# A two-layer graph network on one core: node tiles dealt to gather groups in turn, a reordered prologue, row selection in blocks

## The chip, the cores and the metric

One core of one Trainium2 chip. The metric is the device time of one execution in microseconds (us). The kernel before takes 1111.01 us, the median of 3 runs (1110.2 to 1111.8).

## What is computed

3125 nodes with 48 features, 103125 edges sorted by their destination `dst`, each with a source `src` and 48 edge features. Two layers, each on a normalised and rectified copy h of the node table:

```python
h = jnp.maximum(_layernorm(x), 0.0)
m = relu(h[src] + edge_attr)                         # layer 0
x = x + (1.0 + eps[0]) * h + segment_sum(m, dst)
h = jnp.maximum(_layernorm(x), 0.0)                  # layer 1
e = (h[dst] - h[src]) @ theta_w.T + theta_b + (h @ phi_w.T + phi_b)[src]
x = x + segment_max(e, dst)                          # 0 where a node has no edge
```

Layer 1 is done with two per-node tables: the part of e that depends on `src` is one table, gathered per edge like h in layer 0; the part that depends on `dst` is added after the maximum.

## The kernel before, in words

**Tiling.** The edges are laid out as 128 partitions with 806 edges each (COLS). A chunk is 31 columns (T), so a layer has 26 chunks (CHUNKS). The nodes are 25 tiles (A) of 128.

**Two ways to gather a row of the table.** Of the 31 edge columns of a chunk, 16 (Q) are gathered by TensorE and 15 (G) by GpSimd.
- GpSimd (L427) issues one indirect DMA for each column, reading `table_d` in DRAM by the indices in `src_i`: 390 in a layer. It starts once the table's stores have landed (L456). It may run two chunks ahead of VectorE (L422) or, in layer 1, of ScalarE (L424).
- TensorE (L1050) multiplies a one-hot matrix of the keys with the table `parts`. The 25 tiles are 5 groups (H) of 5 (Z). A key selects the group and the row in the tile: the one-hot of group h compares the keys with `level[h]`, and the product has the 5 tiles of the group side by side, 240 columns. `masks` then pick one of the five on VectorE (`pick`, L802). Before, group h holds the tiles 5h to 5h+4; the key is the group times 128 plus the node mod 128, found by integer shifts and a multiplication by 13 (L743 to L747), and the masks come from the tile's place in its group (L846 to L857). The table is split in two parts (a rounded value and the rest, SPLITS), so a chunk is 4 PSUM groups (j) x 5 one-hots x 4 columns x 2 parts = 160 matmuls.

**Who makes the one-hots.** Of the 5 of each chunk VectorE makes 3 (L758, DH) and ScalarE 2 (L501 and L506). They are made a chunk ahead.

**The loop.** In a chunk of layer 0 VectorE picks the 4 PSUM groups and adds the edge features, adds the 15 gathered columns to them (`add_gathered`, L827), and announces the sum. ScalarE then fills `msg` with the rectified and transposed sum (L547), VectorE runs a segmented scan over it (L765), and ScalarE unpacks the states to `rows` (L537), which SyncE stores to `scan_d`. After a layer the last edge of each node is gathered from `scan_d` (L468).

**Row selection.** To know the last edge of each node, TensorE looks up, after each chunk of layer 0 but the first, the row that holds the nodes of one tile (`find_row`, L1033 and L1034), with `rowsel`, which ScalarE makes once in chunk 0 (`select_rows`, L602 to L606, 3 blocks of 11, 11 and 3 tiles). It stands between the second one-hot of chunk 1 and the `msg` of chunk 0 on ScalarE.

**The prologue.** SyncE's queue loads the transposed sources (`cols_i`), x in two groups of 15 and 10 tiles, and `src`; stores the keys once they are made; loads `dst`; loads the keys of chunks 0 and 1, broadcast to all partitions (L298); stores the table's two groups when VectorE has them ready (L307); then loads edge features (L311). VectorE makes the keys, normalises the first group (sum L713, centring L715, squares L716, their sum L717, reciprocal L721, scaling L723), then the second; between these the rest of the first group's split is taken (L727). ScalarE does the two roots (L482) and the casts to `parts` (L488). Then come `same` (L844), the masks, and the spans (L865 to L870). Every order here is written out by hand; on each engine the instructions run in program order.

Of the kernel before, what the change touches and what calls it, by code (L numbers as in the profile page):

```python
# [19 lines left out]
def gnn_two_layer_kernel(nc, x, src, src_cols, dst, edge_attr, eps, theta_t, theta_b, phi_t, phi_b, out):  # L20
# [28 lines left out]
    assert A == Z * H and Z * D <= SLOT and 13 * (A - 1) >> 6 == H - 1  # L49
# [16 lines left out]
    HALF = COLS // 2  # L66
    assert A < CHUNKS
# [4 lines left out]
    with ExitStack() as ctx:  # L72
# [20 lines left out]
        parts = sb("parts", [P, H, SPLITS, Z * D], F32R)  # L93
# [61 lines left out]
        edges_in = sem("edges_in")  # L155
# [20 lines left out]
        consts_ready = sem("consts_ready")  # L176
        squares_ready = sem("squares_ready")
# [66 lines left out]

        def of_tiles(n, a, b):

            if a % Z == 0 and b % Z == 0:
                return parts[:, a // Z:b // Z, n, :]
            return parts[:, a // Z, n, a % Z * D:(a % Z + b - a) * D]

        def side_by_side(tile, a, b):
            if a % Z == 0 and b % Z == 0:
                return tile[:, a:b, :].rearrange("p (h z) f -> p h (z f)", z=Z)
            return tile[:, a:b, :].rearrange("p a f -> p (a f)")
# [9 lines left out]
        low_i, high_i = as_int(msg), as_int(state[1])  # L264
# [11 lines left out]
        block_i, group_i = (as_int(v)[:, 0:CHUNKS * Q].rearrange("p (k q) -> p k q", q=Q) for v in (msg, state[1]))  # L276

        @block.sync
        def _(sp):
# [7 lines left out]
            def load_edges(tile, v):  # L287
                head = v[0:(P - 1) * COLS].rearrange("(p t) -> p t", p=P - 1)
                sp.dma_start(tile[:, 0:LAST], full_cols(v)).then_inc(edges_in, 16)
                sp.dma_start(tile[0:P - 1, LAST:COLS], head[:, LAST:COLS]).then_inc(edges_in, 16)  # L290

            load_edges(src_i, src)
# [22 lines left out]
            store_table(0, hid, *FIRST[1], 2)  # L315
            for s in range(2):
                load_attr(s, s)
# [73 lines left out]
        def _(pool):  # L391
# [62 lines left out]
            pool.wait_ge(edges_in, 64)  # L454
# [19 lines left out]
        def _(act):  # L474
# [9 lines left out]

            def cast_part(L, g, n, tile, a, b):
                if n:
                    act.wait_ge(rest_ready[L][n - 1], g + 1)
                nc.scalar.copy(of_tiles(n, a, b), side_by_side(tile if n == 0 else atab, a, b)).then_inc(part_cast[L][n], 1)  # L488
# [660 lines left out]
```

## Time and profile before

| | |
|---|---|
| median of 3 runs | 1111.01 us |
| the profiled execution, its time | 1108.91 us |
| its span, first to last instruction | 1106.9 us |
| granted TensorE clock, mean of the span | 0.946 |
| busy: TensorE, VectorE, ScalarE, GpSimd | 1000.3, 960.1, 807.3, 798.9 us |
| layer 0's gathers on GpSimd | 22.0 to 509.2 us |
| layer 1's first gather on GpSimd | 569.5 us |

PE is TensorE, PEld its weight loads, DVE VectorE, ACT ScalarE, POOL GpSimd, SP SyncE, and a q behind one of them its queue. A row of the timeline has start, duration, engine, line, operation, output and input, and in brackets how long the engine was idle before and what ended that. A row of a group has busy us and mean ns, then idle us before it.

### The profile page before, as it was taken

What the parts mean: (1) busy time and instruction counts of PE and PEld (TensorE: products, weight loads), DVE (VectorE), ACT (ScalarE), POOL (GpSimd) and SP (SyncE); (2) the same over time, 40 slices, a digit from 0 to 9 for tenths busy, and PEclk for the clock granted to TensorE, in tenths of its full rate; (3) what the DMA queues carried; (4) which work ended last, traced back from release to release, by engine and by line L of the source; (5) the groups of instructions that cost most, each with busy time, mean ns of one, the idle gap of its engine ahead of it and who ended that gap; (6) DMA issues with size and microseconds to landing.
All of it is one profiled execution on the core that took longest, in us unless ns stands there. A gap on an engine that the chain in (4) does not pass through costs nothing.

```text
span 1106.9 us, 22701 instructions
## 1 busy us (share of the span) xinstructions
PE 1000.3 (90%) x8580; PEld 990.8 (90%) x8580; DVE 960.1 (87%) x1401; ACT 807.3 (73%) x630; POOL 798.9 (72%) x861
## 2 busy tenths in 40 slices
PE   1999999999999999994689999999999999999940
PEld 1999999999999999994689999999999999999940
DVE  8899999999999999987758989988998989889742
ACT  4889898988888988885255777767787778768620
POOL 5777777777777777774747777777777777777745
PEclk9999999999999999997569999998999999999955
DMA  7153534353444353542122333333333333323222
GB/s 193 40 168 99 164 103 159 103 159 110 152 110 152 101 160 95 162 117 65 24 48 68 86 94 85 94 85 94 85 94 85 94 85 94 85 79 81 74 46 32
DMA packets 73291, 111.41 MB, mean 101 GB/s; under 512 B 29138, under 2 KB 62770, under 8 KB 73264
## 3 DMA queue, kind: packets, MB, share of 16 engines
q1 hardware_dynamic: 46512, 90.64, 23.5%
q0 software_dynamic: 26752, 20.45, 13.1%
q8 instruction: 12, 0.20, 0.1%
q14 instruction: 15, 0.12, 0.0%
HBM read 69.37 MB, written 41.65 MB: 100 GB/s over the span
## 4 chain that ended last, share of the span: by engine, by line
POOL 37%; PE 35%; issue 16%; ACT 6%; DVE 4%; DMA 1%; POOLq 0%; ACTq 0%; DVEq 0%
PE banks L1050 34%; POOL attr L427 33%; POOL val L468 4%; ACT gap L501 2%; ACT onehot L506 2%; DVE state L765 1%; ACT msg L547 1%; PE banks L1034 1%; DMA val<-scan_d,end_i 0%; DVE onehot L758 0%; DVE banks L802 0%; ACT rows L604 0%; ACT rows L602 0%; ACT banks L554 0%; ACT signed L495 0%
## 5 line engine op out<-in xcount | busy, mean ns | idle before, releaser
L1050 PE MATMUL banks<-parts,onehot 128*128 128x240 f32 x8320 | 958.6, 278 | 36.3 <-DVE onehot L758 22.5
L1050 PEld LDWEIGHTS banks<-parts,onehot 128*128 128x128 f32 x8320 | 952.1, 191 | 39.7 <-issue 19.3
L427 POOL DMA_INDIRECT attr<-table_d,src_i x390 | 368.1, 944 | 130.6 <-issue 118.5
L427 POOL DMA_INDIRECT gat<-table_d,src_i x390 | 368.7, 945 | 129.1 <-issue 118.5
L758 DVE TENSOR_SCALAR onehot<-keyraw,level 128x2052 fp32r<-128x2052 f16 x156 | 365.6, 2344 | 9.0 <-DVE attr L815 6.6
L537 ACT COPY rows<-state 128x1488 f32<-128x1488 f32 (+1 forms) x52 | 152.7, 2937 | 126.2 <-DVE state L765 117.0
L802 DVE COPY_PREDICATED banks<-mine,banks 128x384 f32<-128x384 uint8 (+1 forms) x416 | 189.7, 456 | 28.6 <-PE banks L1050 15.0
L547 ACT ACTIVATE msg<-attr 128x1488 f32<-128x1488 f32 (+1 forms) x52 | 154.1, 2963 | 79.1 <-DMA attr<-table_d,src_i 59.5
L501 ACT ACTIVATE gap<-keyraw,below 128x2052 f16<-128x2052 f16 x104 | 208.6, 2006 | 1.7
L506 ACT ACTIVATE onehot<-gap 128x2052 fp32r<-128x2052 f16 x104 | 199.4, 1918 | 1.7
L765 DVE TENSOR_TENSOR_SCAN state<-banks,msg 128x512 f32<-128x512 f32 (+1 forms) x156 | 178.3, 1198 | 1.8
L802 DVE COPY_PREDICATED attr<-mine,banks 128x192 f32<-128x192 uint8 x208 | 78.7, 378 | 7.2
L468 POOL DMA_INDIRECT val<-scan_d,end_i x50 | 48.9, 979 | 38.2 <-issue 25.9
L815 DVE TENSOR_TENSOR attr<-banks,attr 128x192 f32<-128x192 f32 x104 | 37.1, 357 | 3.6
L817 DVE COPY attr<-banks 128x192 f32<-128x192 f32 x104 | 37.1, 357 | 3.6
L771 DVE COPY msg<-state 128x48 f32<-128x48 f32 x50 | 12.3, 247 | 31.0 <-ACT msg L547 31.0
L541 ACT ACTIVATE banks<-same 128x496 f32 (+2 forms) x52 | 30.4, 585 | 0.1
L495 ACT ACTIVATE signed<-banks,node 128x403 bf16<-128x403 f32 x50 | 30.0, 600 | 0.0
L827 DVE TENSOR_TENSOR attr<-banks,gat 128x720 f32<-128x720 f32 (+2 forms) x27 | 23.6, 873 | 4.2 <-DMA gat<-table_d,src_i 3.7
L482 ACT ACTIVATE nstat<-nstat,ln_eps 128x5 f32<-128x5 f32 (+4 forms) x8 | 2.4, 300 | 33.0 <-DVE nstat L717 33.0
L1080 PE MATMUL banks<-carry,fixsel 128*128 128x49 f32 x100 | 21.8, 414 | 0.6 <-DVE carry L963 0.6
L1080 PEld LDWEIGHTS banks<-carry,fixsel 128*128 128x128 f32 x100 | 21.5, 332 | 0.9 <-DVE carry L963 0.9
(144 smaller groups left out, 234.4 us busy)
## 6 DMA issues: line engine op xcount, KB each, us to landing
scan_d<-rows SPq DMA_DIRECT2D x50, 744.0 KB, 3.4
keyraw<-key_d SPq DMA_DIRECT2D x52, 513.0 KB
attr<-in_edge_attr_dram SPq DMA_DIRECT2D x24, 744.0 KB, 4.5
gat<-table_d,src_i POOLq DMA_INDIRECT x390
attr<-table_d,src_i POOLq DMA_INDIRECT x390, 2.5
scan_d<-rows SPq DMA_DIRECT2D x2, 600.0 KB
val<-scan_d,end_i POOLq DMA_INDIRECT x50, 2.5
attr<-in_edge_attr_dram SPq DMA_DIRECT2D x1, 651.0 KB, 4.8
```

Source lines behind the costliest of these rows:

```text
L427: nc.gpsimd.indirect_dma_start(out=to[:, t, :], out_offset=None, in_=table_d[L].ap(), in_offset=bass.IndirectOffsetOnAxis(ap=src_i[:, of:o ...
L468: nc.gpsimd.indirect_dma_start(out=val[:, a, :], out_offset=None, in_=scan_d[L].ap(), in_offset=bass.IndirectOffsetOnAxis(ap=end_i[:, a:a ...
L501: nc.scalar.activation(gap[:].rearrange("p (r c) -> p r c", r=KROWS), keys_of(s), ACT.Abs, bias=below[:, h:h + 1]).then_inc(gap_made, 1)
L506: nc.scalar.activation(onehot[s][:, h, :], gap[:], ACT.Relu, bias=1.0, scale=-1.0).then_inc(onehot_act[L], 1)
L537: nc.scalar.copy(rows[s][:, t0:t1, :], tile[:, :, 1:t1 - t0 + 1].rearrange("p f t -> p t f")).then_inc(unpacked[L], 1)
L547: nc.scalar.activation(to[:, :, 1:t1 - t0 + 1].rearrange("p f t -> p t f"), attr[s][:, t0:t1, :], ACT.Relu if L == 0 else ACT.Copy).then_i ...
L758: nc.vector.tensor_scalar(onehot[s][:, h, :], keys_of(s), level[:, h:h + 1], None, ALU.is_equal).then_inc(onehot_dve[L], 1)
L765: nc.vector.tensor_tensor_scan(to[:, n * w:(n + 1) * w], keep_part, msg_part[:, n * w:(n + 1) * w], 0.0, *scan_ops(L)).then_inc(scanned[L], 1)
L802: return nc.vector.copy_predicated(to, mine[s][:, bit, q0:q0 + n].unsqueeze(2).to_broadcast([P, n, width * D]), ps[:, 0:n, a * D:b * D])
L815: nc.vector.tensor_tensor(own, ps[:, 0:n, 0:D], own, ALU.add).then_inc(psum_read[0], 1)
L1050: last_one = nc.tensor.matmul(ps_gat[j % 2][:, o, 0:Z * D], onehot[s][:, h, q * P:(q + 1) * P], parts[:, h, n, :], start=(h == 0 and o % 2 ...
L1080: last_one = nc.tensor.matmul(ps_fix[:, a // FB, o:o + D + 1], fixsel[:, a * P:(a + 1) * P], carry[:], start=True, stop=True)
```

## The change

- Node tile a now belongs to group a mod 5. The key is the node mod 640, by three float operations. `parts` is laid out by part, tile, feature; a matmul reads `parts[:, n, h:A:H, :]`, five runs of 48 values with a step of five tiles, where it read 240 values in a row. TensorE waits for the whole table ahead of its first matmul in each layer. The masks come from comparisons of `src` with multiples of 640, 4 operations for 9.
- The two groups' normalisation is interleaved on VectorE; the squares are ScalarE's; the rests are taken later.
- SyncE's queue: the key load of chunk 0, the two table stores, then `dst`, then the key load of chunk 1. The odd columns of `src` and `dst` come in two transfers each (112 and 15 partitions) where one moved 127. Waits on `src` and on `dst` are separate.
- `masks` ahead of `same` on VectorE.
- `select_rows` in blocks: the first block stays ahead of the `msg` of chunk 0, the other two come after it. TensorE's chunks 1 to 4 are unrolled, so that they wait for one block only.

```diff
@@ tiles in parts, and the loads @@
-        parts = sb("parts", [P, H, SPLITS, Z * D], F32R)
+        parts = sb("parts", [P, SPLITS, A, D], F32R)
...
-            load_edges(src_i, src)
+            def load_edges(tile, v, landed):
+                head = v[0:(P - 1) * COLS].rearrange("(p t) -> p t", p=P - 1)
+                sp.dma_start(tile[:, 0:LAST], full_cols(v)).then_inc(landed, 16)
+                for p0, p1 in ((0, EVEN), (EVEN, P - 1)):
+                    sp.dma_start(tile[p0:p1, LAST:COLS], head[p0:p1, LAST:COLS]).then_inc(landed, 16)
+
+            load_edges(src_i, src, src_in)
             sp.wait_ge(keys_made, 1)
             sp.dma_start(key_d.ap().rearrange("(q c) -> q c", q=P), keys).then_inc(key_out, 16)
...
-            load_edges(dst_i, dst)
             sp.wait_ge(key_out, 16)
-            for s in range(2):
-                load_key(0, s, s)
+            load_key(0, 0, 0)
...
             store_table(0, hid, *FIRST[0], 1)
             store_table(0, hid, *FIRST[1], 2)
+            load_edges(dst_i, dst, dst_in)
+            load_key(0, 1, 1)
@@ GpSimd @@
-            pool.wait_ge(edges_in, 64)
+            pool.wait_ge(src_in, 48)
@@ ScalarE, prologue @@
+            def square(n, a, b):
+                act.wait_ge(centred, n)
+                nc.scalar.activation(hid[:, a:b, :], cen[:, a:b, :], ACT.Square).then_inc(squared, 1)
...
-            root(1, *FIRST[0])
+            for g in range(2):
+                square(g + 1, *FIRST[g])
+            for g in range(2):
+                root(g + 1, *FIRST[g])
             act.wait_ge(consts_ready, 1)
-            act.wait_ge(table_ready[0], 1)
-            cast_part(0, 0, 0, hid, *FIRST[0])
-            root(2, *FIRST[1])
-            cast_part(0, 0, 1, hid, *FIRST[0])
-            for n, h in enumerate(range(DH, H)):
-                find_gap(0, n, 0, 0, h)
+            for g in range(2):
+                act.wait_ge(table_ready[0], g + 1)
+                cast_part(0, g, 0, hid, *FIRST[g])
+            find_gap(0, 0, 0, 0, DH)
+            for g in range(2):
+                cast_part(0, g, 1, hid, *FIRST[g])
+            close_gap(0, 0, DH)
+            for n, h in enumerate(range(DH + 1, H)):
+                act.wait_ge(onehot_act[0], n + 1)
+                find_gap(0, n + 1, 0, 0, h)
                 close_gap(0, 0, h)
-                if h == DH:
-                    act.wait_ge(table_ready[0], 2)
-                    cast_part(0, 1, 0, hid, *FIRST[1])
-                act.wait_ge(onehot_act[0], n + 1)
-            cast_part(0, 1, 1, hid, *FIRST[1])
+            act.wait_ge(onehot_act[0], AH)
@@ ScalarE, chunk @@
                 if L == 0 and first:
-                    select_rows()
+                    select_rows(0, 1)
                 picks_done(L, k, s, r)
                 fill_msg(L, msg, s)
...
+                if L == 0 and first:
+                    select_rows(1, BLOCKS)
@@ VectorE @@
-            step(nc.vector.tensor_scalar(high_i, cols_i, 7, None, ALU.logical_shift_right))
-            step(nc.vector.tensor_scalar(high_i, high_i, 13.0, None, ALU.mult))
-            nc.vector.tensor_scalar(low_i, cols_i, P - 1, None, ALU.bitwise_and)
-            step(nc.vector.tensor_scalar(high_i, high_i, 6, 7, ALU.logical_shift_right, ALU.logical_shift_left))
-            nc.vector.tensor_tensor(keys, high_i, low_i, ALU.add).then_inc(keys_made, 1)
-            dve.wait_ge(x_in[0], 16)
-            layernorm_relu(1, *FIRST[0]).then_inc(table_ready[0], 1)
-            dve.wait_ge(x_in[1], 32)
-            layernorm_relu(2, *FIRST[1], lambda: take_rest(0, 0, hid, *FIRST[0])).then_inc(table_ready[0], 1)
+            KEYS, ROUND = float(H * P), 1.5 * 2 ** 23
+            step(nc.vector.tensor_scalar(quotient, cols_i, 1.0 / KEYS, 0.5 / KEYS - 0.5, ALU.mult, ALU.add))
+            step(nc.vector.tensor_scalar(quotient, quotient, ROUND, -ROUND, ALU.add, ALU.add))
+            nc.vector.scalar_tensor_tensor(keys, quotient, -KEYS, cols_i, ALU.mult, ALU.add).then_inc(keys_made, 1)
+            for g in range(2):
+                dve.wait_ge(x_in[g], 16 * (g + 1))
+                centre(g + 1, *FIRST[g])
+            for g in range(2):
+                sum_squares(g + 1, *FIRST[g])
+            for g in range(2):
+                scale(g + 1, *FIRST[g])
...
             onehot_of(0, 0, 0, 0, [0])
-            take_rest(0, 1, hid, *FIRST[1])
+            for g in range(2):
+                take_rest(0, g, hid, *FIRST[g])
             onehot_of(0, 0, 0, 0, range(1, DH))
...
+            dve.wait_ge(src_in, 48)
+            step(nc.vector.tensor_scalar(upper, src_pe, 2 * KEYS, 2 * KEYS, ALU.is_ge, ALU.mult))
+            nc.vector.tensor_scalar(bits[0], src_pe, 2 * KEYS, None, ALU.is_ge)
+            nc.vector.tensor_scalar(bits[2], src_pe, 4 * KEYS, None, ALU.is_ge)
+            nc.vector.scalar_tensor_tensor(bits[1], upper, KEYS, src_pe, ALU.add, ALU.is_le).then_inc(masks_made, 1)
+            dve.wait_ge(dst_in, 48)
@@ TensorE @@
-                        if j == 0 and first:
-                            pe.wait_ge(part_cast[L][SPLITS - 1], parts_until(L, h))
+                        if j == 0 and first and h == 0:
+                            pe.wait_ge(part_cast[L][SPLITS - 1], len((FIRST, NODES)[L]))
...
-                                    ps_gat[j % 2][:, o, 0:Z * D], onehot[s][:, h, q * P:(q + 1) * P], parts[:, h, n, :],
+                                    ps_gat[j % 2][:, o, 0:Z * D], onehot[s][:, h, q * P:(q + 1) * P], parts[:, n, h:A:H, :],
...
                 gather_chunk(L, 0, 0, True)
-                with pe.Fori(0, PAIRS - 1) as i:
+                for k in range(1, 5):
+                    gather_chunk(L, k, k % 2, blocks=1)
+                with pe.Fori(2, PAIRS - 1) as i:
                     for d in range(2):
                         gather_chunk(L, 2 * i + 1 + d, 1 - d)
```

In the new functions `centre` is the sum and the centring, `sum_squares` the sum of the squares, `scale` the reciprocal and the scaling, each with the operations and shapes of before.

## Rows read from the trace of the kernel before

**Rows 1.** The page: the chain that ended last, shares of the span by line

```profile
PE banks L1050 34%; POOL attr L427 33%; POOL val L468 4%; ACT gap L501 2%; ACT onehot L506 2%; DVE state L765 1%; ACT msg L547 1%; PE banks L1034 1%; DMA val<-scan_d,end_i 0%; DVE onehot L758 0%; DVE banks L802 0%; ACT rows L604 0%; ACT rows L602 0%; ACT banks L554 0%; ACT signed L495 0%
```

**Rows 2.** The page: TensorE's matmuls, layer 0's gathers on GpSimd, VectorE's one-hots

```profile
L1050 PE MATMUL banks<-parts,onehot 128*128 128x240 f32 x8320 | 958.6, 278 | 36.3 <-DVE onehot L758 22.5
...
L427 POOL DMA_INDIRECT gat<-table_d,src_i x390 | 368.7, 945 | 129.1 <-issue 118.5
L758 DVE TENSOR_SCALAR onehot<-keyraw,level 128x2052 fp32r<-128x2052 f16 x156 | 365.6, 2344 | 9.0 <-DVE attr L815 6.6
```

**Rows 3.** Timeline: the first gather of layer 0 on GpSimd

```profile
22.01 1.06 POOL L427 DMA_INDIRECT gat<-table_d,src_i  x1 [10.58 <-DMA table_d<-hid]
```

**Rows 4.** Waits from 370 to 515 us: waiting, released by: us, times, longest

```profile
DVE attr L827 <- DMA gat<-table_d,src_i: 2.8, 5, 0.7
```

**Rows 5.** Timeline of TensorE alone: early, middle and end of layer 0

```profile
66.23 0.34 PE L1034 MATMUL banks<-dst_c,rowsel 128*128 128x403 f16 x1
...
102.93 0.34 PE L1034 MATMUL banks<-dst_c,rowsel 128*128 128x403 f16 x1
...
438.58 5.64 PE L1050 MATMUL banks<-parts,onehot 128*128 128x240 f32 x48 [0.50 <-ACT onehot L506]
...
509.07 0.34 PE L1034 MATMUL banks<-dst_c,rowsel 128*128 128x403 f16 x1
```

**Rows 6.** Timeline: the keys, and the normalisation of both groups

```profile
3.94 0.74 DVE L743 TENSOR_SCALAR state<-rows 128x806 int32<-128x806 int32 x1
...
6.47 1.00 DVE L747 TENSOR_TENSOR rows<-state,msg 128x806 f16<-128x806 int32 x1
...
8.31 0.91 DVE L715 SCALAR_TENSOR_TENSOR cen<-nstat,xin 128x720 f32<-128x720 f32 x1
...
11.14 0.31 ACT L482 ACTIVATE nstat<-nstat,ln_eps 128x15 f32<-128x15 f32 x1 [8.57 <-DVE nstat L717]
...
11.77 0.91 DVE L723 SCALAR_TENSOR_TENSOR hid<-cen,nstat 128x720 f32<-128x720 f32 x1
...
12.77 0.79 ACT L488 CAST parts<-hid 128x720 fp32r<-128x720 f32 x1 [1.32 <-DVE hid L723]
...
16.29 0.66 DVE L723 SCALAR_TENSOR_TENSOR hid<-cen,nstat 128x480 f32<-128x480 f32 x1
```

**Rows 7.** DMA, 0 to 36 us: issues, KB each, us to landing

```profile
keyraw<-key_d SPq DMA_DIRECT2D x3, 513.0 KB
...
table_d<-hid SPq DMA_DIRECT2D x1, 360.0 KB, 7.2
table_d<-hid SPq DMA_DIRECT2D x1, 240.0 KB, 4.2
```

**Rows 8.** DMA from 17 to 19 us: packets

```profile
DMA packets 1923, 0.38 MB, mean 190 GB/s; under 512 B 1910, under 2 KB 1923, under 8 KB 1923
```

**Rows 9.** DMA from 545 to 548 us: a store of layer 1's table, us to landing

```profile
table_d<-cen SPq DMA_DIRECT2D x1, 120.0 KB, 2.1
```

**Rows 10.** Timeline: chunks 0 and 1 on ScalarE

```profile
31.84 2.01 ACT L501 ACTIVATE gap<-keyraw,below 128x2052 f16<-128x2052 f16 x1
...
40.90 1.45 ACT L602 ACTIVATE rows<-fixsel,span 128x1408 f32<-128x1408 f32 x1
...
51.66 2.96 ACT L547 ACTIVATE msg<-attr 128x1488 f32<-128x1488 f32 x1
...
58.59 2.79 ACT L537 COPY rows<-state 128x1488 f32<-128x1488 f32 x1 [2.08 <-DVE state L765]
...
67.09 1.92 ACT L506 ACTIVATE onehot<-gap 128x2052 fp32r<-128x2052 f16 x1
```

**Rows 11.** Timeline: the start of layer 1 on ScalarE

```profile
567.91 0.60 ACT L488 CAST parts<-val 128x192 fp32r<-128x192 f32 x2
...
591.98 2.96 ACT L547 ACTIVATE msg<-attr 128x1488 f32<-128x1488 f32 x1 [15.01 <-DMA attr<-table_d,src_i]
```

**Rows 12.** The page: ScalarE's unpacking of the states

```profile
L537 ACT COPY rows<-state 128x1488 f32<-128x1488 f32 (+1 forms) x52 | 152.7, 2937 | 126.2 <-DVE state L765 117.0
```

More of the change, by code:

```diff
@@ L48, in gnn_two_layer_kernel @@
     QW = KROWS * KROW
-    assert A == Z * H and Z * D <= SLOT and 13 * (A - 1) >> 6 == H - 1
+    assert A == Z * H and Z * D <= SLOT
     DH = 3
@@ L66, in gnn_two_layer_kernel @@
     HALF = COLS // 2
+    BLOCK = T * D // P
+    BLOCKS = -(-A // BLOCK)
+    assert BLOCK >= 4
     assert A < CHUNKS
@@ L243, in node_rows, with flat_tiles @@
             return v[0:(A - 1) * P, :].rearrange("(a b) f -> b a f", b=P)
+        def flat_tiles(tile, a, b):
+            return tile[:, a:b, :].rearrange("p a f -> p (a f)")
         def of_tiles(n, a, b):
[L247 to L254, printed above, removed]
+            return flat_tiles(parts[:, n, :, :], a, b)
         def by_time(flat, n):
@@ L275, in keys_of @@
             return keyraw[s][:, :, 0:KROW]
-        block_i, group_i = (as_int(v)[:, 0:CHUNKS * Q].rearrange("p (k q) -> p k q", q=Q) for v in (msg, state[1]))
+        upper = as_int(state[1])[:, 0:CHUNKS * Q].rearrange("p (k q) -> p k q", q=Q)
         @block.sync
@@ L591, in chunk, with select_rows @@
                     count_row(k - 1, 1)
-            def select_rows():
+                if L == 0 and first:
+                    select_rows(1, BLOCKS)
+            def select_rows(n0, n1):
                 act.wait_ge(span_ready, 1)
                 act.wait_ge(numbers_done, 1)
-                most = T * D // P
-                for n, a in enumerate(range(0, A, most)):
-                    b = min(a + most, A)
+                for n in range(n0, n1):
+                    a, b = n * BLOCK, min((n + 1) * BLOCK, A)
                     cut = slice(a * P, b * P)
@@ L708, in over_features, with layernorm_relu @@
                 return v.unsqueeze(2).to_broadcast([P, n, D])
-            def layernorm_relu(n, a, b, between=None):
+            def layernorm_relu(n, a, b):
                 x_, c, h = xin[:, a:b, :], cen[:, a:b, :], hid[:, a:b, :]
@@ L717, in layernorm_relu @@
                 nc.vector.tensor_reduce(squares, h, AX_X, ALU.add).then_inc(squares_ready, 1)
-                if between:
-                    between()
                 dve.wait_ge(std_ready, n)
@@ L1027, in _, with find_row @@
         def _(pe):
-            def find_row(k, half):
-                pe.wait_ge(rowsel_ready, 1)
+            def find_row(k, half, blocks):
+                pe.wait_ge(rowsel_ready, blocks)
                 pe.wait_ge(row_read, 2 * k + half + 1)
@@ L1034, in find_row, with gather_chunk @@
                 nc.tensor.matmul(ps_row[:, 0:HALF], sel, dst_c[:, cols], start=True, stop=True).then_inc(row_mm, 1)
-            def gather_chunk(L, k, s, first=False):
+            def gather_chunk(L, k, s, first=False, blocks=BLOCKS):
                 for j in range(NS):
@@ L1055, in gather_chunk @@
                     if L == 0 and not first and j in (1, NS - 1):
-                        find_row(k - 1, int(j > 1))
-            def parts_until(L, h):
-                return sum(a < (h + 1) * Z for a, _ in (FIRST, NODES)[L])
+                        find_row(k - 1, int(j > 1), blocks)
             def layer(L):
                 gather_chunk(L, 0, 0, True)
-                with pe.Fori(0, PAIRS - 1) as i:
+                for k in range(1, 5):
+                    gather_chunk(L, k, k % 2, blocks=1)
+                with pe.Fori(2, PAIRS - 1) as i:
                     for d in range(2):
```

45 lines of the change are left out of this document (24 added, 21 removed).

## The prediction

> **What bounds the kernel now.** I read the chain of waits first. Two names carry it: TensorE's one-hot matmuls with 34% of the span, and GpSimd's gathers of layer 1, line 427, with 33% [rows 1]. So the layers seem to have different limits: layer 0 TensorE, layer 1 GpSimd. That is only what a chain shows that picks one releaser at each step, so I compare the two paces next.
>
> GpSimd first. In layer 0 its gathers are busy 368.7 us and then idle 118.5 us on issue, 487.2 us for 390 gathers, 1.249 us each and 18.74 us for the 15 of a chunk [rows 2]. It has no other wait of size, so layer 0's gathers are one block: the first begins at 22.01, after a wait for the store of the table [rows 3], and the last ends 487.2 later, at 509.2. TensorE: the look-up that closes chunk 1 is at 66.23, the one that closes chunk 3 at 102.93 [rows 5], 18.35 a chunk. At this pace chunk 25 would close at 66.23 + 24 x 18.35 = 506.6. It closes at 509.07 [rows 5], 2.5 us late. The reason is visible late in the layer: VectorE's addition of the gathered columns waits five times for the gathers to land [rows 4], and TensorE finds a one-hot missing at 438.58 [rows 5], since ScalarE, which waits for the sum, is late with it. So GpSimd, 0.4 us a chunk slower than TensorE, has caught up with it by then, and **the end of layer 0 is set by when GpSimd starts**. TensorE has 2.5 us in hand.
>
> Between the layers all is one chain behind that end, and in layer 1 ScalarE waits 15.01 us for GpSimd's gathers in chunk 0 already [rows 11]. Its tail follows GpSimd too. So a shift of the first gather shifts the whole kernel, as long as TensorE gains at least that shift less 2.5 us.
>
> **The change, part by part.**
>
> *Keys.* They run from 3.94 to 7.47 in five operations on 806 elements. The new three: one like the first (0.74), one like it or cheaper (0.6), one like the last (1.00) [rows 6]. With 0.02 between them they end at 6.35, 1.1 us earlier. A load of keys (513 KB each [rows 7]) can go out after the key store, which then lands about 1 us earlier, near 9.7.
>
> *Normalisation.* Operations on 720 elements take 0.91, on 480 elements 0.66, a reciprocal 0.25 (11.48 to 11.74), a root 0.31 [rows 6]. Before, the first group's table is ready at 12.68 and the second's at 16.95, because VectorE does the first group's root wait and the 0.90 us of its rest ahead of the second's end. Interleaved: centring 1 from 6.35 to 8.2, centring 2 to 9.5, sums of squares 1 and 2 to 10.45 and 11.1, reciprocal and scaling 1 to 12.2, 2 to 13.05. ScalarE's squares, sized by its 0.79 us cast of 720 elements [rows 6], end at 9.0 and 10.1, both ahead of the sums that need them; its roots end at 10.8 and 11.4, and the first is ready when VectorE asks. VectorE loses 1.6 us of squares and both waits. So the first table group comes at 12.2 (0.5 earlier), the second at **13.05 (3.9 earlier)**. What hides the squares is that ScalarE was idle there, 8.57 us before its first root [rows 6].
>
> *Table stores.* SyncE issues each when it is ready. Before, the 360 KB store landed 7.2 us after its issue and the 240 KB one 4.2 after (issued at about 17.0, landed at 21.2, first gather 0.8 later) [rows 7]. They stood behind `dst` and 1 MB of keys. Now one key load of 513 KB is ahead, issued near 9.8, and should be through near 12.7. The bound from below: 1910 small packets went in 2 us [rows 8], so the table's 3200 of 192 B need 3.35 us; a store of 640 packets (0.67 us) landed 2.1 after issue [rows 9], so 1.4 is fixed; 12.2 + 3.35 + 1.4 = 16.95. The bound from above: the first store again takes 7.2, so 19.4, and the second 1.3 more, 20.7. I take 17.3, near the lower one, because the queue ahead is shorter. **First gather at 18.1, 3.9 us earlier** (bounds 17.75 and 21.5, that is 4.3 and 0.5).
>
> *What was moved behind the stores.* `dst` is issued at about 14 and lands near 20, the second keys near 22, the edge features near 25. VectorE needs `dst` only after its one-hots and masks: one-hot 0 from 13.05, the two rests, one-hots 1 and 2 (2.34 each [rows 2]) to 21.7, masks with 4 operations (each under 0.74; I take 2.0 together) to 23.7. So nothing waits for `dst`. If it lands at 27, TensorE loses those 3 us and GpSimd none.
>
> *TensorE's start.* It waits for all of the table's parts at its first matmul: last cast near 17.7, where it had begun at 19.3 and stopped twice. No cost.
>
> *Row selection in blocks.* ScalarE's work for chunk 1 begins once masks and `same` are made, 24.9 instead of 31.84. Its next 9.1 us (to 40.90 before [rows 10]) end at 34.0; the first block, 11 of 25 tiles of the 10.65 us before `msg`, ends near 38.5. `msg` of chunk 0 then waits for the sum, about 42 by the landing of 15 gathers (18.1 + 18.7 + some 2), where it began at 51.66. Behind it now stand 6.2 us of blocks 2 and 3, so the wait moves: late next is ScalarE's last one-hot of chunk 2. Before, 14.4 us from the end of `msg` to its end at 69.01, of which 2.08 were a wait for the scan [rows 10]. Now 45.0 + 6.2 + 12.3 = 63.5. TensorE wants it 3.6 us into chunk 2, at 70.1 before, so its gain is about **6 us**, and its own pace would end layer 0 at 500.6. GpSimd's end is 505.2, 4.6 later: GpSimd stays the bound.
>
> *Strided table.* A matmul reads five runs of 48. The trace has no such matmul. The bound from below is nothing. The bound from above: ScalarE's unpacking, which reads with a step of 128 B, takes 2937 ns for 1488 elements [rows 12], 1.97 ns each, while line 602 takes 1.45 us for 1408 in a row [rows 10], 1.03 each. So a distant element costs up to 0.94 ns, and 5 jumps 4.7 ns a matmul. 
>
> *Layer 1.* TensorE waits for the last cast, to 568.51 [rows 11], instead of beginning at 566.66: 1.85 us. The cover is ScalarE's 15.01 us wait for the gathers in chunk 0. Unrolled chunks 1 to 4: chunk 25 is unrolled already and goes at full pace. Nothing.
>
> **The sum.** 3.9 us off the profiled execution: span 1106.9 to 1103.0, its time 1108.91 to 1105.0. That one lies 2.1 below the median of the runs; off the median, 1111.0 - 3.9 = **1107.1 us**. A measurement of this kernel can tell about 0.2%, 2.2 us, from no change.
>
> **Rivals.**
> 1. *The stores land late.* The first key load, the odd columns of `src` and 3200 small packets share the engines, and the first gather comes 1.5 to 2.5 us earlier. For it: before, the store took 7.2 us. Against: one load of keys less ahead of it. 1109.0.
> 2. *TensorE gains too little.* Blocks 2 and 3 delay ScalarE in chunk 2; a late `dst` or colder clock adds to it. If TensorE gains under 1.4 us, it sets layer 0's end; with no gain, 506.6 against 509.07: 2.5 us off, 1108.5. Against: 6 us worked out.
> 3. *The strided read costs.* At 4.7 ns, 4160 matmuls of layer 0 take 19.6 us more: 500.6 + 19.6 = 520.2, 11.1 after the end of before; in layer 1 0.75 us a chunk, just inside GpSimd's 18.74. 1122. It decides from 1.1 ns a matmul (500.6 + 4.6), and makes the kernel slower than before from 2.0. For it: TensorE is busy 90% with nothing to cover it in layer 0. Against: what VectorE shows.
> 4. *The key store gains more than taken*, and keys, then tables go through without a queue, or VectorE's float operations are shorter: 1 us more, 1106.0.
>
> **Chances.** My forecast (first gather 3 to 4.8 us earlier) 0.63, rival 1 0.14, rival 2 0.07, rival 3 0.09, rival 4 0.07. Faster by over 0.2% (below 1108.8): forecast and rival 4, 0.70, and about a third of rivals 1 and 2, in all 0.77; rivals 1 and 2 give 0.14 within 0.2%; rival 3 0.09 slower. The range reaches from a microsecond under rival 4 to just above rival 1, 1105.0 to 1109.8, and leaves out rival 3.
>
> **What would show it.** The first gather on GpSimd at 18.1 and its last 487 later; table groups ready at 12.2 and 13.05; the stores landed by 17.3; `msg` of chunk 0 at about 42; TensorE's look-up closing chunk 1 near 56; layer 0's last at 505.2; mean matmul duration unchanged; layer 1's first gather at 565.6; GpSimd's 1.249 us unchanged. It is wrong if the first gather comes early and the last look-up doesn't follow (rival 2 or 3), or if TensorE's chunks take over 18.74.

## The result and the profile after

The changed kernel takes 1104.53 us, the median of 5 runs (1104.28 to 1105.46). The kernel before took 1110.20 in the 5 runs beside it; the three runs of before that the forecast took are the first three of these five. The ratio is 0.9949, with a 95% interval of 0.9934 to 0.9963: faster, by 0.4 to 0.7%. The forecast was 1107.1, with a range of 1105.0 to 1109.8, so the time lies 0.5 us under the range. In the profiled executions the span went from 1106.9 to 1102.7, 4.2 us less; the medians moved 5.7.

The page of the kernel after, the chain's shares by line and the groups of TensorE's matmuls and of layer 0's gathers, which answer to [rows 1, 2]:

```profile
PE banks L1075 43%; POOL attr L431 27%; POOL val L472 4%; ACT onehot L514 2%; ACT gap L509 1%; DVE state L794 1%; PE banks L1059 1%; ACT msg L558 0%; DMA val<-scan_d,end_i 0%; DVE banks L831 0%; DMA attr<-table_d,src_i 0%; DVE onehot L787 0%; DMA keyraw<-key_d 0%; ACT signed L503 0%; ACT banks L565 0%
...
L1075 PE MATMUL banks<-parts,onehot 128*128 128x240 f32 x8320 | 958.6, 277 | 31.1 <-ACT parts L496 20.3
...
L431 POOL DMA_INDIRECT gat<-table_d,src_i x390 | 368.7, 945 | 126.1 <-issue 118.5
```

The matmuls have the same mean (277 ns, 278 before), the gathers the same 368.7 and 118.5 us. The chain gives TensorE more and GpSimd less than [rows 1] did, though nothing in either pace changed: where two paces are nearly equal, the chain's shares jump from one to the other.

The timeline of the kernel after, which answers to [rows 3, 6, 10]: the squares of the first group, the scaling of both groups, the first gather, `msg` of chunk 0.

```profile
8.47 0.80 ACT L491 ACTIVATE hid<-cen 128x720 f32<-128x720 f32 x1 [5.90 <-DVE cen L744]
...
11.26 0.91 DVE L754 SCALAR_TENSOR_TENSOR hid<-cen,nstat 128x720 f32<-128x720 f32 x1
...
12.33 0.66 DVE L754 SCALAR_TENSOR_TENSOR hid<-cen,nstat 128x480 f32<-128x480 f32 x1
...
18.17 1.06 POOL L431 DMA_INDIRECT gat<-table_d,src_i  x1 [7.52 <-DMA table_d<-hid]
...
41.55 3.02 ACT L558 ACTIVATE msg<-attr 128x1488 f32<-128x1488 f32 x1 [3.05 <-DVEq L861]
```

The second table group is ready at 12.99 (forecast 13.05), the first gather begins at 18.17 (18.1), `msg` at 41.55 (42).

TensorE alone in the kernel after, against [rows 5]: the look-up that closes chunk 1, the one-hot it misses in chunk 2, the look-up behind it, the one that closes chunk 3, the last of layer 0.

```profile
58.28 0.33 PE L1059 MATMUL banks<-dst_c,rowsel 128*128 128x403 f16 x1 [0.78 <-ACT signed L503]
...
63.99 7.27 PE L1075 MATMUL banks<-parts,onehot 128*128 128x240 f32 x48 [1.73 <-ACT onehot L514]
71.10 0.18 PE L1058 MATMUL banks<-pidx_h,rowsel 128*128 128x1 f16 x1
...
98.64 0.34 PE L1059 MATMUL banks<-dst_c,rowsel 128*128 128x403 f16 x1
```

```profile
505.22 0.34 PE L1059 MATMUL banks<-dst_c,rowsel 128*128 128x403 f16 x1
```

The last one is at 505.22 where 505.2 was forecast. Layer 1's first gather begins at 565.54 (forecast 565.6, 569.48 before), and the span ends 0.3 us under the 1103.0 of the sum. So the way of the 3.9 us is seen at each station. What is not in the sum is the rest of the medians' 5.7.

The granted TensorE clock around the 48 matmuls at 63.99 matters below. A row has the stretch, its length, the busy time of PE, PEld, DVE, ACT and POOL, the granted clock, the DMA share and GB/s.

```profile
62.00:64.00 2.00, 0.27 (x4) 0.08 (x2) 0.68 (x1) 1.98 (x2) 1.39 (x3) 1.00 0.08 12
...
66.00:67.00 1.00, 1.00 (x7) 1.00 (x6) 0.93 (x3) 1.00 (x3) 0.77 (x1) 0.50 0.19 25
```

TensorE waits from 62.26 to 63.99, and from about 65 to 68 us its clock is at 0.50, the lower of its two levels (1.2 and 2.4 GHz). Hence the 7.27 us.

### The profile page after: what moved, and what is told of

Read it like the earlier page. It is cut to its first block, busy times and chain, and to the rows that moved or that the text cites. A ratio compares the mean times of both kernels' runs of the same rounds, so it can differ in the third digit from the quotient of the medians.

```text
span 1102.7 us, 22616 instructions
## 1 busy us (share of the span) xinstructions
PE 1000.7 (91%) x8580; PEld 991.7 (90%) x8580; DVE 956.6 (87%) x1392; ACT 809.7 (73%) x632; POOL 798.2 (72%) x861
## 4 chain that ended last, share of the span: by engine, by line
PE 44%; POOL 31%; issue 14%; ACT 6%; DVE 3%; DMA 2%; ACTq 0%; POOLq 0%; DVEq 0%
PE banks L1075 43%; POOL attr L431 27%; POOL val L472 4%; ACT onehot L514 2%; ACT gap L509 1%; DVE state L794 1%; PE banks L1059 1%; ACT msg L558 0%; DMA val<-scan_d,end_i 0%; DVE banks L831 0%; DMA attr<-table_d,src_i 0%; DVE onehot L787 0%; DMA keyraw<-key_d 0%; ACT signed L503 0%; ACT banks L565 0%
## 5 line engine op out<-in xcount | busy, mean ns | idle before, releaser
L1075 PEld LDWEIGHTS banks<-parts,onehot 128*128 128x128 f32 x8320 | 952.9, 191 | 33.8 <-issue 20.5
L431 POOL DMA_INDIRECT gat<-table_d,src_i x390 | 368.7, 945 | 126.1 <-issue 118.5
L787 DVE TENSOR_SCALAR onehot<-keyraw,level 128x2052 fp32r<-128x2052 f16 x156 | 365.6, 2344 | 8.7 <-DVE attr L844 6.6
L514 ACT ACTIVATE onehot<-gap 128x2052 fp32r<-128x2052 f16 x104 | 199.5, 1918 | 1.7
L800 DVE COPY msg<-state 128x48 f32<-128x48 f32 x50 | 12.3, 247 | 20.5 <-ACT msg L558 20.3
L565 ACT COPY banks<-attr 128x720 f32<-128x720 f32 x26 | 19.6, 753 | 0.0
```

What stands on the lines that cost most here:

```text
L431: nc.gpsimd.indirect_dma_start(out=to[:, t, :], out_offset=None, in_=table_d[L].ap(), in_offset=bass.IndirectOffsetOnAxis(ap=src_i[:, of:o ...
L514: nc.scalar.activation(onehot[s][:, h, :], gap[:], ACT.Relu, bias=1.0, scale=-1.0).then_inc(onehot_act[L], 1)
L787: nc.vector.tensor_scalar(onehot[s][:, h, :], keys_of(s), level[:, h:h + 1], None, ALU.is_equal).then_inc(onehot_dve[L], 1)
L1075: last_one = nc.tensor.matmul(ps_gat[j % 2][:, o, 0:Z * D], onehot[s][:, h, q * P:(q + 1) * P], parts[:, n, h:A:H, :], start=(h == 0 and o ...
```

## The experiments

Each kernel was timed in five rounds beside the kernel before. The edits are against the kernel named.

### Is the first gather the bound, and what was the base?

**before_again**: the kernel before, unchanged.

> The kernel before, unchanged. The change gained 5.7 us by the medians (1110.2 to 1104.5) but 4.2 us by the two profiled spans (1106.9 to 1102.7). Theory G: the first gather on GpSimd alone sets the end, and the profiled execution of before lay some 1.5 us under its own median by chance of its start; then executions of this kernel spread over 1108.5 to 1112, and the span of each follows its first gather's start (22.0 in the profile of before) at 1084.9 after it. Theory T: in an ordinary execution of before TensorE is late by more than GpSimd; then a profile of it has a first gather at 22.0 and a closing look-up of layer 0 past 509.1.

Measured: 1109.38 (11 executions, 1108.77 to 1110.26), and 1109.14 for the 25 of the kernel before on the same chip; ratio 0.9999 (0.9990 to 1.0008). Its profile has the first gather at 21.83 and the last look-up at 509.01. The executions of before spread from 1108.44 to 1110.91 here, and to 1111.79 in the next comparison. So the 1111.01 from which I subtracted was 1.9 above the level that 25 executions give. Theory T's mark, a late look-up beside a first gather at 22.0, is not there. But this profile is of the fastest of the 11 executions, and theory T speaks of ordinary ones, so it does not settle that.

**before_blocks**: the row selection in blocks, and TensorE's chunks 1 to 4 unrolled, in the kernel before.

```diff
-                    select_rows()
+                    select_rows(0, 1)
                 picks_done(L, k, s, r)
...
+                if L == 0 and first:
+                    select_rows(1, BLOCKS)
...
-                with pe.Fori(0, PAIRS - 1) as i:
+                for k in range(1, 5):
+                    gather_chunk(L, k, k % 2, blocks=1)
+                with pe.Fori(2, PAIRS - 1) as i:
```

> The kernel before with the row selection in blocks alone. TensorE's chunk 2 comes 4 to 6 us earlier, GpSimd's first gather stays at 22.0. Theory G: no change, ratio 1.000 (within 0.1%), layer 0's last look-up at 509.1. Theory T: 1 to 2 us faster (ratio 0.9985), since the lead of TensorE pays in ordinary executions. A third theory, that TensorE sets the end of layer 0: 4 to 6 us faster.

Measured: 1109.84, ratio 1.0003 (0.9994 to 1.0012). The time is as theory G has it, but TensorE's part of the expectation fell, and with it the test: a lead that TensorE does not get cannot show what a lead is worth. TensorE alone in this kernel:

```profile
64.21 0.33 PE L1037 MATMUL banks<-dst_c,rowsel 128*128 128x403 f16 x1 [1.88 <-ACT signed L497]
...
69.91 5.64 PE L1053 MATMUL banks<-parts,onehot 128*128 128x240 f32 x48 [1.75 <-ACT onehot L508]
75.40 0.18 PE L1036 MATMUL banks<-pidx_h,rowsel 128*128 128x1 f16 x1
```

The look-up that closes chunk 1 is at 64.21, 2.0 us earlier than before (66.23 [rows 5]), after 1.88 us of waiting for ScalarE to count the look-up before it. The look-up after chunk 2's first groups is at 75.40, and it was at 75.38 before, so the lead is lost there; 1.75 us of it go on a wait for ScalarE's one-hot. ScalarE's counting and this one-hot both stand behind blocks 2 and 3 in its order.

**after_no_blocks**: the reverse, in the changed kernel.

```diff
-                    select_rows(0, 1)
+                    select_rows(0, BLOCKS)
...
-                if L == 0 and first:
-                    select_rows(1, BLOCKS)
```

> The changed kernel with all of the row selection ahead of the first msg, as before. The first gather stays at 18.2. Msg of chunk 0 begins near 44.8 instead of 41.6, the waits after it go. Theory G: the time stays at 1104.5 (ratio to before 0.9949), as TensorE has 4.6 us in hand. Theory T: 1 to 2 us slower than the changed kernel, 1106.

Measured: 1105.25, ratio to before 0.9964 (0.9950 to 0.9977); the changed kernel itself had 1104.53 and 1104.94 on two other chips, so 0.3 to 0.7 apart, within what the chips differ. `msg` of chunk 0 begins at 44.91, as expected. TensorE's mark is clear:

```profile
62.53 5.65 PE L1073 MATMUL banks<-parts,onehot 128*128 128x240 f32 x48 [0.47 <-ACT onehot L514]
68.02 0.18 PE L1056 MATMUL banks<-pidx_h,rowsel 128*128 128x1 f16 x1
```

68.02 against 71.10. Of these 3.1 us the clock has its part: here the 48 matmuls take 5.65 us, not 7.27. The changed kernel in its second profile (after_again, below), where the clock stays at 1.00, shows the blocks alone:

```profile
63.69 5.64 PE L1075 MATMUL banks<-parts,onehot 128*128 128x240 f32 x48 [1.75 <-ACT onehot L514]
69.17 0.18 PE L1058 MATMUL banks<-pidx_h,rowsel 128*128 128x1 f16 x1
...
96.72 0.34 PE L1059 MATMUL banks<-dst_c,rowsel 128*128 128x403 f16 x1
```

69.17 against 68.02: the selection in blocks sets TensorE back by 1.2 us in chunk 2, for nothing. The end does not see it, since GpSimd sets it: the first gather is at 18.01 and layer 0's last look-up at 505.14, though TensorE is 3.1 us earlier here than in the first profile of the kernel after.

**after_late_gathers**: GpSimd's work made longer ahead of the first gather.

```diff
                 pool.wait_ge(table_out[L], 16 * len((FIRST, NODES)[L]))
+                if L == 0:
+                    pool.wait_ge(numbers_done, 1)
+                    nc.gpsimd.iota(fixsel[:], [[1, A * P]], base=0, channel_multiplier=0, allow_small_or_imprecise_dtypes=True
+                                   ).then_inc(numbers_done, 1)
+                    pool.wait_ge(numbers_done, 2)
...
-                act.wait_ge(numbers_done, 1)
+                act.wait_ge(numbers_done, 2)
```

> The changed kernel with 2.8 us of other work on GpSimd (an iota over 3200 columns) ahead of the first gather of layer 0, which then begins at about 21.0. Theory G: the whole kernel is later by the same 2.8 us, 1107.3 (ratio to before 0.9974), layer 0's last look-up at 508.0. If TensorE set the end: nothing, 1104.5.

The timeline of this kernel, its first gather, and TensorE's last look-up of layer 0:

```profile
20.23 1.06 POOL L431 DMA_INDIRECT gat<-table_d,src_i  x1 [0.29 <-POOL fixsel L463]
```

```profile
507.11 0.34 PE L1064 MATMUL banks<-dst_c,rowsel 128*128 128x403 f16 x1
```

The iota cost 2.1 us of the start, not 2.8, as it overlaps the 0.8 us from the landing to the first gather. The last look-up moved from 505.22 to 507.11, 1.9 us, and the median is 1106.89 (1106.19 to 1107.54), 2.0 over the 1104.94 of after_again and 2.4 over the first 1104.53. The end follows GpSimd's start, one for one within what these numbers can tell.

All fourteen profiles say the same. Their first gathers lie between 17.9 and 28.2 us, and from the first gather to the end of the span it is 1084.5 to 1087.3 us in every one. The three with more than 1086 (after_again, after_old_queue, before_new_queue) are those in which the gathers themselves are slower: those of both layers are busy 737.9 to 738.6 us there, and 736.5 to 736.9 in the other eleven. before_new_queue also answers theory T: its profile is of an execution 1.2 us above its own median, TensorE's look-up that closes chunk 3 is at 102.94 as before, and the last one (508.71) comes 487.95 after the first gather.

### What each part of the change is worth

**after_again**: the changed kernel once more, on the chip of the next three.

> The changed kernel, unchanged, beside the kernel before on one chip. The kernel before had 1109.1 in 25 runs on one chip, 1110.2 in 5 on another and 1111.0 in the 3 that the forecast took. Theory G (the first gather's start, 22.0 to 18.2, is the whole gain): the difference of the medians is 3.9 to 4.6, ratio 0.996, and each execution's span lies within 1 us of 1102.7. If the first comparison's 5.7 was the change's: ratio 0.9949 again.

Measured: 1104.94 beside 1109.49 for 17 executions of before, ratio 0.9961 (0.9947 to 0.9975): 4.6 us. The first comparison had 5.7 us, and the two intervals overlap. The five executions are 1106.77, 1104.94, 1104.86, 1105.45 and 1104.91. The profiled one is the first, and its span of 1105.0 misses the expectation that all lie within 1 us of 1102.7. Its page shows most of the reason; GpSimd's gathers of both layers, VectorE's and ScalarE's one-hots:

```profile
L431 POOL DMA_INDIRECT attr<-table_d,src_i x390 | 369.0, 946 | 130.6 <-issue 118.6
L431 POOL DMA_INDIRECT gat<-table_d,src_i x390 | 369.6, 948 | 125.4 <-issue 118.6
L787 DVE TENSOR_SCALAR onehot<-keyraw,level 128x2052 fp32r<-128x2052 f16 x156 | 365.6, 2344 | 8.7 <-DVE attr L844 6.5
...
L514 ACT ACTIVATE onehot<-gap 128x2052 fp32r<-128x2052 f16 x104 | 199.5, 1918 | 1.7
```

Its first gather begins at 17.94, earlier than in the first profile, and still its span is 2.3 us longer. A gather takes 946 and 948 ns instead of 944 and 945, while VectorE's one-hots keep 2344 ns and ScalarE's 1918. In each layer that is 0.9 us, plus 0.1 of issue: 2.0 of the 2.5 us by which its span behind the first gather is longer. So the pace of GpSimd's indirect DMAs, which lies on the path in both layers, is one thing by which executions of one kernel differ. It is not the only one: the profiled execution of after_one_tail is 1.3 us above its median with gathers of 944 and 945 ns.

**after_old_queue**: `dst` and both key loads ahead of the table stores again.

```diff
-            sp.wait_ge(key_out, 16)
-            load_key(0, 0, 0)
+            load_edges(dst_i, dst, dst_in)
+            sp.wait_ge(key_out, 16)
+            for s in range(2):
+                load_key(0, s, s)
...
-            load_edges(dst_i, dst, dst_in)
-            load_key(0, 1, 1)
```

> The changed kernel with the queue's old order: dst and both key loads ahead of the table stores. The table is ready as early as in the changed kernel (12.2 and 13.0). If the queue order is worth something by itself, the stores land behind 1 MB of keys, the first gather begins at 20.0 to 21.0 and the kernel is 2 to 2.8 us slower than the changed one. If the normalisation alone gave the gain: first gather at 18.2 to 18.7, nothing lost.

DMA of this kernel from 0 to 36 us, as in [rows 7], then of the changed kernel:

```profile
table_d<-hid SPq DMA_DIRECT2D x1, 360.0 KB, 6.3
table_d<-hid SPq DMA_DIRECT2D x1, 240.0 KB, 6.8
...
key_d<-rows SPq DMA_DIRECT2D x1, 201.5 KB, 3.2
```

```profile
table_d<-hid SPq DMA_DIRECT2D x1, 360.0 KB, 3.8
table_d<-hid SPq DMA_DIRECT2D x1, 240.0 KB, 4.3
...
key_d<-rows SPq DMA_DIRECT2D x1, 201.5 KB, 2.8
```

The stores take 6.3 and 6.8 us to landing, behind a megabyte of keys, against 3.8 and 4.3. First gather at 20.44; 1107.92 us, ratio to before 0.9984 (0.9975 to 0.9993), 3.0 slower than after_again where 2 to 2.8 were expected. The first gather is 2.3 to 2.5 us later; the rest is within the intervals.

**after_dve_squares**: squares on VectorE, the rest as changed.

```diff
-            for g in range(2):
-                square(g + 1, *FIRST[g])
...
-                nc.vector.scalar_tensor_tensor(c, over_features(total, b - a), -1.0 / D, x_, ALU.mult, ALU.add).then_inc(centred, 1)
+                step(nc.vector.scalar_tensor_tensor(c, over_features(total, b - a), -1.0 / D, x_, ALU.mult, ALU.add))
+                nc.vector.tensor_tensor(hid[:, a:b, :], c, c, ALU.mult).then_inc(squared, 1)
```

> The changed kernel with the squares on VectorE, still interleaved. VectorE has 0.91 + 0.66 us more ahead of the second table group, less the 0.35 of waits that they fill: the first gather begins 1.2 to 1.5 us later, at 19.5, and the kernel is 1.2 to 1.5 us slower than the changed one. If the store's landing is set by what stands ahead in the queue and not by when it is issued: nothing.

First gather at 19.44, 1.3 to 1.5 us later, 1106.32 us, 1.4 over after_again. As expected.

**after_runs_together**: the gathered table is read in a row. The columns that TensorE gathers hold other nodes' rows than the reference asks for.

```diff
-   ... onehot[s][:, h, q * P:(q + 1) * P], parts[:, n, h:A:H, :],
+   ... onehot[s][:, h, q * P:(q + 1) * P], parts[:, n, Z * h:Z * (h + 1), :],
```

> The changed kernel with a matmul's 240 columns read in a row again (from tiles 5h to 5h+4 where h, h+5, ... are wanted, so the gathered rows of TensorE's columns are those of other nodes). Strided reads free: mean of a matmul and the 9.15 us of 80 of them stay, the time stays at the changed kernel's. Strided reads cost: blocks of 80 matmuls get shorter than 8.96 us between look-ups; the end stays where GpSimd sets it.

1105.11 us. TensorE alone, a block of 80 matmuls between look-ups, in this kernel and in the changed one:

```profile
70.80 9.30 PE L1075 MATMUL banks<-parts,onehot 128*128 128x240 f32 x80
```

```profile
71.16 9.30 PE L1075 MATMUL banks<-parts,onehot 128*128 128x240 f32 x80
```

9.30 us both. Here five runs of 48 values cost nothing.

**before_new_queue**: the kernel before with the queue's new order alone (its transfers of 127 partitions stay).

```diff
-            load_edges(dst_i, dst)
-            sp.wait_ge(key_out, 16)
-            for s in range(2):
-                load_key(0, s, s)
+            sp.wait_ge(key_out, 16)
+            load_key(0, 0, 0)
...
+            load_edges(dst_i, dst, dst_in)
+            load_key(0, 1, 1)
```

> The kernel before with the queue's new order alone (chunk 0's keys, table stores, dst, chunk 1's keys); normalisation as before, so the table groups are ready at 12.7 and 16.95. The changed kernel with the old order lost 2.5 us at the first gather (20.44). If the two parts add up: the first gather at 22.0 - 2.5 = 19.5 and the time 2.5 us under before. If they overlap (each is short where the other holds the stores up): the second store is issued at 17.0, 2.7 to 4.3 to landing, first gather at 20.5 to 22.0, and the time 0 to 1.5 us under before.

First gather at 20.76, 1.25 earlier than before; 1108.29 us beside 1109.05, ratio 0.9992 (0.9983 to 1.0001). By the times alone that is not clear of no change; the first gather carries the reading. It is where the second expectation had it, at 20.5 to 22.0. The new order alone gives 1.25 us and all but the new order 1.57 (22.01 to 20.44), 2.8 together, where the whole change has 3.84. So the two parts are worth more together than one by one. With the new order alone the second store lands 2.9 us after its issue, but the table is ready no earlier than before; with the early table alone the store takes 6.8 us, behind the keys.

**after_one_tail**: the odd columns of `src` and `dst` in one transfer of 127 partitions.

```diff
-                for p0, p1 in ((0, EVEN), (EVEN, P - 1)):
-                    sp.dma_start(tile[p0:p1, LAST:COLS], head[p0:p1, LAST:COLS]).then_inc(landed, 16)
+                sp.dma_start(tile[0:P - 1, LAST:COLS], head[:, LAST:COLS]).then_inc(landed, 16)
```

> The changed kernel with the odd columns of src and dst in one transfer of 127 partitions each, as before. If that transfer runs through one DMA engine and holds up what comes behind it there: the key store takes 3.2 us to landing (2.8 in the changed kernel), the first one-hots come 0.4 to 1 us later, the first gather up to 1 us later, the time 0 to 1 us slower. If not: nothing.

DMA of this kernel from 0 to 36 us:

```profile
table_d<-hid SPq DMA_DIRECT2D x1, 360.0 KB, 5.3
table_d<-hid SPq DMA_DIRECT2D x1, 240.0 KB, 5.7
...
key_d<-rows SPq DMA_DIRECT2D x1, 201.5 KB, 4.2
```

The key store behind it lands after 4.2 us, not 2.8, and so the key load and the table stores behind that are late as well (5.3 and 5.7 against 3.8 and 4.3). First gather at 19.34; 1105.66 us beside 1109.05, a ratio of 0.9969 (0.9957 to 0.9981) where after_again has 0.9961. A transfer of 21 KB costs 1.2 us at the first gather, more than the 0 to 1 expected. In before_new_queue, with the same transfer of 127 partitions ahead, the key store landed after 2.9 us; there the keys are made about 0.8 us later (7.47 against 6.69), so what the transfer costs seems to hang on how soon a store follows it. That it works by holding up one of the DMA engines was expected, and the runs do not show it.

### Two versions that were to beat both

The keys are made on GpSimd, GpSimd's constants follow after, and the selection is whole. In the first version x's first group is loaded ahead of the transposed sources, in the second all of x. The diff shows the added operations only.

```diff
+            nc.gpsimd.tensor_copy(colsf, cols_i).then_inc(key_step, 1)
+            nc.gpsimd.tensor_scalar(quotient, colsf, 1.0 / KEYS, 0.5 / KEYS - 0.5, ALU.mult, ALU.add).then_inc(key_step, 1)
+            nc.gpsimd.tensor_scalar(quotient, quotient, ROUND, -ROUND, ALU.add, ALU.add).then_inc(key_step, 1)
+            nc.gpsimd.tensor_scalar(quotient, quotient, -KEYS, None, ALU.mult).then_inc(key_step, 1)
+            nc.gpsimd.tensor_tensor(keys, quotient, colsf, ALU.add).then_inc(keys_made, 1)
```

> A version to beat both: the keys are made on GpSimd (a cast, three scalar operations' worth and a sum, 806 elements each) instead of VectorE, x's first group is loaded ahead of the transposed sources, GpSimd's constants come after, the row selection is whole ahead of msg again. VectorE's 2.4 us of keys leave the path to the table: first gather 1.5 to 2.3 us earlier than 18.2, the keys 2 to 4 us later, which TensorE's 3 us in hand and the 3 us from the whole selection cover. Theory G: 1102.5 to 1103.5 (ratio 0.9940). If GpSimd and VectorE hold each other up in the prologue: the first gather stays near 18, and TensorE may end layer 0: 1105 to 1107.

> The same with all of x loaded ahead of the transposed sources. The second group of x is there when VectorE wants it, so the first gather is as early as in the version with the sources second or up to 1 us earlier; the keys are 1 to 1.5 us later than there, and TensorE is nearer to setting layer 0's end. Theory G: within 0.7 us of that version, below or above by which of the two waits is the longer.

1113.86 and 1114.95 us, slower than before (ratios 1.0041 and 1.0055). The timeline of the first:

```profile
7.08 0.87 POOL L407 TENSOR_SCALAR msg<-attr 128x806 f32<-128x806 f32 x1
...
8.04 3.24 POOL L409 TENSOR_SCALAR msg<-msg 128x806 f32<-128x806 f32 x1
...
11.09 0.66 DVE L767 SCALAR_TENSOR_TENSOR hid<-cen,nstat 128x480 f32<-128x480 f32 x1
11.36 2.52 POOL L411 TENSOR_SCALAR msg<-msg 128x806 f32<-128x806 f32 x1
...
15.87 0.37 SPq L299 DMA_DIRECT2D key_d<-rows  x1
...
18.49 3.83 SPq L310 DMA_DIRECT2D table_d<-hid  x2
...
26.74 1.09 POOL L446 DMA_INDIRECT gat<-table_d,src_i  x1 [2.49 <-DMA table_d<-hid]
```

The table is ready at 11.75, 1.2 us earlier than in the changed kernel, so that half worked. But one scalar operation on 806 elements took 0.87 us and the next two, of the same shape, 3.24 and 2.52; the keys came at 15.8. And the table's stores stand behind the key store and the key load on SyncE's queue, so that they were issued at 18.49 only, 6.7 us after the table was ready, and the first gather began at 26.74, where 15.9 to 16.7 was expected. I had weighed the late keys for TensorE alone, and not for the queue that they hold up.

## Why the prediction was wrong

**The bound: right.** The end of layer 0 follows the first gather. after_no_blocks moves TensorE and not the end; after_late_gathers moves the first gather and with it the end. before_blocks says nothing on this, as TensorE's lead was gone in chunk 2.

**The two table groups, the stores, the way down: right in size.** 12.17 and 12.99 for 12.2 and 13.05, the first gather at 18.17 for 18.1, 505.22 for 505.2, 565.54 for 565.6, the span 1102.7 for 1103.0. Within it the keys ended at 6.69, not 6.35: the first of their operations began at 4.27, not 3.94 [rows 6], as `cols_i` took 3.5 us to land where it took 3.2. The squares end where ScalarE was idle. The worth of the odd columns' split was not in the sum as a term: I gave the key store's landing 1 us and the table nothing, and chose a value near the lower of two bounds for the stores "because the queue ahead is shorter". after_one_tail shows that without the split the first gather would be at 19.34. So the sum came out by a term that it did not hold, and that the first gather came so near to 18.1 is in part luck.

**TensorE's gain: right in size while the clock holds, but not earned by the blocks; without effect.** About 6 us were forecast, from a one-hot at 63.5. It came at 63.93, TensorE went on at 63.99, and in after_again the look-up that closes chunk 3 is at 96.72 for 102.93, 6.2 us; TensorE's own pace would end layer 0 at 96.72 + 22 x 18.35 = 500.4, for 500.6 forecast. In the first profile of the kernel after the clock at 0.50 takes 1.6 us of it (7.27 for 5.64): 98.64, 4.3 us, and 502.3. The forecast set the gain down under the row selection in blocks. With the whole selection (after_no_blocks) this look-up is at 95.57, 7.4 us earlier than before, so the blocks do not earn the gain but take 1.2 us back. ScalarE's work for chunk 1 begins at 25.07 instead of 31.84 [rows 10]; that this earns it is an inference, as no run takes it away alone. What was missed is that a look-up waits until ScalarE has counted the one before it (0.78 us idle at 58.28), and that counting is now behind blocks 2 and 3. The look-up that closes chunk 1 was at 58.28, not near 56.

**The step that failed is the base of the sum**: "off the median, 1111.0 - 3.9 = 1107.1". The profiled execution had 1108.91, and I took the 2.1 us between it and the median of 3 runs for a fixed distance. It was none. The executions of before have medians of 1109.14 (25), 1109.49 (17) and 1109.05 (16), near the 1108.91 of the profiled one; the 3 runs all lay above these. Only 7 of those 58 executions reach 1110.2, the lowest of the 3. With the median of the 58, 1109.2 - 3.9 = 1105.3, and the range's width around it would have held the 1104.53. So 1.8 of the 2.6 us by which the forecast missed lie in the base. Of what differs between executions the traces show GpSimd's pace, 1.0 us a layer in after_again. Why the three runs of before were high stays open, as they have no trace.

**What remains.** The other 0.8 us are a gain larger than the 3.9. Beside 17 executions of before the gain is 4.6 (after_again), by the two first spans 4.2, where the first gather moved 3.84. Layer 0 and the part between the layers give 0.1 of the difference, layer 1 from its first gather to its first gather of states 0.2 (497.92 and 497.71 us); before_again has 498.04 there and after_runs_together 498.23, so this is within what executions differ. That accounts for the spans' 4.2. What the medians have beyond it, 0.4 in after_again and 1.5 in the first comparison, is left open: the interval of after_again reaches from 2.8 to 5.9 us, and that of the first comparison from 4.1 to 7.3.

**The rivals.** The strided read costs nothing (after_runs_together). Late stores did not come, but two ways to them are real: the old order 2.3 us, the single transfer 1.2 us at the first gather. `dst` held up nobody. TensorE's clock did fall, as rival 2 had it, but its gain stayed at 4.3 us, above the 1.4 that it needed. The extra microsecond of rival 4 did not come: the time under the range is not from an earlier first gather.

## What to carry to other kernels

Take the base of a forecast from as many executions as there are, and if a profiled execution lies under the median of three, do not carry the distance over: give it to the range. A start that one engine waits for is worth as much as the whole stream behind it if that stream has no pause (390 gathers of 1.249 us); look there before the engine that is busy 90%. On a queue in order, a small transfer of an odd shape, or a wait for a late operand, can hold up everything behind it, so put what the bound engine waits for ahead of both. And look at the granted clock before a change is blamed for longer matmuls.

## What the runs showed of the hardware

- GpSimd's indirect DMAs go at slightly different paces in different executions, 944 to 948 ns in the mean, with VectorE's and ScalarE's one-hots unchanged to the nanosecond (2344 and 1918 ns). On a path of 780 of them that is 2 us. Three of the fourteen profiles have the slower pace.
- TensorE's granted clock fell to 0.50 for about 3 us after a wait of 1.73 us in the first profile of the kernel after, and stayed at 1.00 after a wait of 1.75 us in after_again. 48 matmuls took 7.27 us in the one and 5.64 in the other.
- 21 KB in one transfer of 127 partitions delayed the store behind it by 1.4 us (4.2 against 2.8 to landing) in the changed kernel, while in before_new_queue a store behind such a transfer landed after 2.9. The Trainium skill, DMA: Bandwidth & Descriptors, section Why a DMA increments its semaphore by 16 and not by 1, says that a transfer is spread over the largest number of engines up to 16 that divides the slowest dimension of both its sides, which makes 127 partitions one engine's. The delay in after_one_tail fits that, but no run here shows the engines one by one.
- Scalar operations on 806 elements took GpSimd 0.87 us and then 3.24 and 2.52 us (1.88 the sum after them). VectorE was busy beside the first and the second, and idle from 11.75 on, beside most of the third, so its work alone does not explain it. The runs do not tell what does.
